# Attention and a routed expert layer on one core: copy of the summed heads ahead of an exponential, two stores ahead of the mask factors, 39 expert tiles instead of 40

### Which function is being tuned?

```python
Q, K, V = (x @ W + b).reshape(8, 512, 16, 8).transpose(0, 2, 1, 3)   # for each of Wq, Wk, Wv
scores = einsum('bhqd,bhkd->bhqk', Q, K) / sqrt(8)
val = sin(pq)*cos(pk) + sin(pk)*cos(pz) + sin(pz)*cos(pq) - threshold   # by head, query, key
mask = sigmoid(val / (temperature + 1e-6))
attn = softmax(scores + 0.3 * log(mask + 1e-6), axis=-1)
x = layernorm(x + einsum('bhqk,bhkd->bhqd', attn, V) @ Wo + bo)
logits = x @ wg.T + bg
vals, idx = top_k(logits, 2)              # weights: softmax over the two, 0 for the others
for e in range(8):
    g, u = x @ Wgate[e].T, x @ Wup[e].T
    out = out + (g * sigmoid(g) * u) @ Wdown[e].T * weights[:, e:e + 1]
x = layernorm(x + out)
```

### Which lines change?

In three places the order or the amount of work differs. In the attention loop ScalarE's copy of the summed heads stands in front of the second exponential of the second step. At the start the store of the mask factors is issued behind the stores of the first two batches, VectorE's residual of the fourth batch stands ahead of the factors, ScalarE's sines stand behind one more part, and one mask argument is three chunks later. The number of expert tiles is 39, the most that any routing of 8,192 rows to 8 experts can need, and the loops leave the last place of the last group empty.

```diff
-ET = 2 * T // TW + NE
-EB = ET * TW // P
-XR = 4
+XR = 4
+ET = (2 * T + NE * (TW - 1)) // TW
+EB = -(-ET // XR) * XR * TW // P
...
-            sp.wait_ge(S["factors_ready"], 1)
-            sp.dma_start(fac_dram, fac16[:].rearrange("p s n f t -> p s (n f) t")).then_inc(S["f_stored"], 16)
...
             for b in range(2):
                 store_parts(b)
+            sp.wait_ge(S["factors_ready"], 1)
+            sp.dma_start(fac_dram, fac16[:].rearrange("p s n f t -> p s (n f) t")).then_inc(S["f_stored"], 16)
             sp.wait_ge(S["f_stored"], 16)
             load_fac(0, 0)
...
-                if k in (4, 9):
-                    first_arg(4 + k // 9)
+                if k in (4, 12):
+                    first_arg(4 + k // 12)
...
                 for r in range(XR):
                     i = XR * g + r
+                    if peeled and i >= ET:
+                        break
...
-            loop(pe, 0, ET // XR, expert, True)
+            loop(pe, 0, (ET + XR - 1) // XR, expert, True)
             down(1, ET - 1, expert_of(ET - 1))
...
                 part0(b)
+                part1(b - 1)
                 if b == 3:
                     sines()
-                part1(b - 1)
...
                         for half in range(2):
+                            if kc == 1 and half == 1 and not (peeled and u == 0):
+                                copy_sums(u - 1, (r + 1) % 2, g, r)
                             act.wait_ge(S["st_ready"], 2 * n + half + 1)
                             A(probs[kc][:, half * 1024:(half + 1) * 1024], st[half][:], ACT.Exp, scale=TPMS
                               ).then_inc(S["exp_done"], 1)
-                            if kc == 1 and half == 1 and not (peeled and u == 0):
-                                copy_sums(u - 1, (r + 1) % 2, g, r)
...
-            for b in range(3):
+            for b in range(4):
                 rest(b)
             dve.wait_ge(S["sincos_ready"], 1)
...
-            rest(3)
             take_v(0)
```

More of the change, by code:

```diff
@@ L85, in build @@
         x1_dram = dram("first_norm", (T, H))
-        y_dram = dram("expert_rows", (2 * T + ET * TW, H))
+        y_dram = dram("expert_rows", (2 * T + EB * P, H))
         arena = sb("arena", [P, 16384])
@@ L385, in _ @@
             for r in range(XR):
-                sp.wait_ge(s2["y_scattered"][r], 32 * (ET // XR))
+                sp.wait_ge(s2["y_scattered"][r], 32 * ((ET - 1 - r) // XR + 1))
             for k in range(NT // YT):
@@ L830, in expert @@
                     silu(1, i)
-            loop(act, 0, ET // XR, expert, True)
-            y_copy(XR - 1, ET - 1)
+            loop(act, 0, (ET + XR - 1) // XR, expert, True)
+            y_copy((ET - 1) % XR, ET - 1)
             for k in range(NT // YT):
@@ L940, in expert @@
                             yo[r][:, n * H:(n + 1) * H], None).then_inc(s2["y_scattered"][r], 16)
-            loop(pool, 0, ET // XR, expert, True)
+            loop(pool, 0, (ET + XR - 1) // XR, expert, True)
             for k in range(NT // YT):
@@ L1247, in expert @@
                     h_mul(1, i)
-            loop(dve, 0, ET // XR, expert, True)
+            loop(dve, 0, (ET + XR - 1) // XR, expert, True)
             def add_up(k):
```

### What did one profiled run look like?

How to read it: one execution, slowest core, us unless ns; L and a number is a source line. 1 busy time by engine, 2 the same in 40 slices (tenths; PEclk the granted TensorE clock), 3 DMA queues, 4 the chain that set the end, 5 groups by cost and what they waited for, 6 DMA issues and landing times.

```text
span 868.0 us, 17940 instructions
## 1 busy us (share of the span) xinstructions
PE 708.2 (82%) x5188; PEld 341.7 (39%) x5189; DVE 549.6 (63%) x1199; ACT 533.7 (61%) x705; POOL 489.9 (56%) x384
## 2 busy tenths in 40 slices
PE   6676999999999999999999994734599999998700
PEld 2411222222222222222222222623498888887700
DVE  5694877787877877777777604969334343433366
ACT  5533888888888888888888767722243433333315
POOL 4572564646455564646556716107577777777562
PEclk9856999999999999999999997855799999999955
DMA  4654564232332323232232212300111211113154
GB/s 131 205 174 144 185 213 123 69 83 65 80 77 69 75 67 78 63 84 72 75 74 70 53 32 77 116 25 0 36 51 53 51 51 52 51 48 51 43 170 121
DMA packets 56246, 72.85 MB, mean 84 GB/s; under 512 B 14036, under 2 KB 37076, under 8 KB 55828
## 3 DMA queue, kind: packets, MB, share of 16 engines
q1 hardware_dynamic: 50228, 60.48, 24.4%
q0 software_dynamic: 5120, 10.50, 4.6%
q10 hardware_dynamic: 864, 1.45, 0.6%
HBM read 36.77 MB, written 18.58 MB: 64 GB/s over the span
## 4 chain that ended last, share of the span: by engine, by line
PE 64%; DVE 11%; DMA 7%; ACT 6%; issue 6%; POOL 4%; SPq 1%; ACTq 0%; POOLq 0%; DVEq 0%
PE bank L487 14%; PE bank L504 13%; PE bank L495 13%; PE bank L641 11%; PE bank L654 6%; PE bank L430 2%; ACT o_sb L767 2%; DVE wgate L1256 2%; DMA v_all<-first_norm,arena 2%; DMA fac<-mask_factors 2%; DVE arena L1187 2%; ACT arena L786 1%; POOL v_all L921 1%; DVE arena L1190 1%; DVE mask L1227 1%
## 5 line engine op out<-in xcount | busy, mean ns | idle before, releaser
L1014 DVE TENSOR_REDUCE neg_max<-bank 128x1 f32<-128x512 f32 x512 | 330.2, 686 | 104.0 <-PE bank L422 103.1
L754 ACT ACTIVATE arena<-bank 128x1024 f32<-128x1024 f32 x256 | 260.9, 1024 | 88.6 <-PE bank L495 74.9
L865 POOL TENSOR_TENSOR l_buf<-e_buf,l_buf 128x1024 f32<-128x1024 f32 x32 | 75.2, 2351 | 174.1 <-ACT e_buf L714 174.1
L422 PE MATMUL bank<-arena 48*128 48x512 bf16 x512 | 167.3, 398 | 5.0 <-DVE neg_max L1014 3.6
L504 PE MATMUL bank<-arena 50*128 50x512 bf16 x512 | 155.2, 383 | 0.0
L487 PE MATMUL bank<-arena,v_cur 128*9 128x512 f32 x1024 | 133.9, 594 | 20.4 <-ACT o_sb L767 20.2
L495 PE MATMUL bank<-mask,fold 128*64 128x512 f16 x1024 | 137.4, 388 | 8.7 <-DMA arena<-m_parts 8.1
L1227 DVE SCALAR_TENSOR_TENSOR mask<-bank,mask 128x512 f32<-128x512 f32 x80 | 55.4, 692 | 116.3 <-ACT mask L819 116.3
L641 PE MATMUL bank<-e_buf,arena 128*128 128x256 f16 x960 | 120.0, 276 | 9.9 <-DVE mask L1227 6.2
L641 PEld LDWEIGHTS bank<-e_buf,arena 128*128 x960 | 93.6, 99 | 24.5 <-issue 13.3
L819 ACT ACTIVATE mask<-bank 128x512 f32<-128x512 f32 x80 | 47.8, 597 | 88.0 <-PE bank L641 88.0
(11 more groups left out here) (178 smaller groups left out, 737.8 us busy)
## 6 DMA issues: line engine op xcount, KB each, us to landing
mask<-arena SPq DMA_DIRECT2D x128, 128.0 KB, 2.3
arena<-qk_parts SPq DMA_DIRECT2D x60, 96.0 KB
wup<-expert_rows SPq DMA_DIRECT2D x16, 256.0 KB, 3.2
arena<-qk_parts SPq DMA_DIRECT2D x60, 64.0 KB
qk_parts<-arena SPq DMA_DIRECT2D x4, 768.0 KB, 5.5
qk_parts<-wup SPq DMA_DIRECT2D x4, 768.0 KB, 5.8
head_outputs<-o_sb SPq DMA_DIRECT2D x128, 18.0 KB
arena<-qk_parts SPq DMA_DIRECT2D x68, 32.0 KB
```

The source lines that it names most:

```text
L422: mm(sm[c % 2], qs[r][0:MROW, b * L + c * P:b * L + (c + 1) * P], ks[r][0:MROW, b * L:(b + 1) * L], start=True, stop=True).then_inc(S["sm_ ...
L754: A(probs[kc][:, half * 1024:(half + 1) * 1024], st[half][:], ACT.Exp, scale=TPMS).then_inc(S["exp_done"], 1)
L865: nc.gpsimd.tensor_tensor(l_buf[:], e_buf[par][:], l_buf[:], ALU.subtract).then_inc(S["mask_sub"], 1)
L1014: V.tensor_reduce(neg_max[:, r, c16:c16 + 1], sm[c16 % 2], AX.X, ALU.max, negate=True).then_inc(S["sm_done"], 1)
```

### What were the times without the change?

| | before |
|---|---|
| time, median of 3 runs | 870.53 us (869.97 to 871.02) |
| profiled execution, its own time | 869.94 us |
| its span in the profile | 868.0 us |
| TensorE (PE) matmul busy | 708.2 us, 82% of the span |
| DVE, ACT, POOL busy | 549.6, 533.7, 489.9 us |
| share of the chain that ended last | PE 64%, DVE 11%, DMA 7%, ACT 6% |
| idle of PE before the sums (L487), put down to the copy (L767) | 20.2 us |
| PE busy, and granted clock, 300 to 500 us | 190.64 of 200 us, 1.00 |
| PE busy, and granted clock, 640 to 800 us | 150.08 of 160 us, 0.99 |
| store of one batch's parts, 768 KB | 5.5 us to land |

### Faster or slower?

The kernel now needs 2.9% less time.

| | before | changed |
|---|---|---|
| time, median | 870.54 us (869.97 to 871.02) | 845.69 us (844.04 to 846.59) |
| profiled execution, its span | 868.0 us | 844.8 us |
| first mask matmul of the attention stage starts | 75.93 us | 73.81 us |
| last sum of the attention stage starts | 520.8 us | 502.3 us |
| first transpose of the expert stage starts | 614.5 us | 596.0 us |

The ratio of the times is 0.9713 (95% interval 0.9695 to 0.973): 24.8 us faster. Between the marks of the table, the profiled executions differ by 2.1 us at the start, 16.4 us in the attention stage (444.9 to 428.5 us from the first mask matmul to the last sum), nothing in the projection and routing (93.7 us in both), 4.8 us in the expert stage (206.6 to 201.8 us) and 0.1 us the other way in the tail: 23.2 us of span.

What follows compares the result with a forecast made beforehand. The prediction took TensorE to set the attention stage's pace; 870.5 us less 18 for the copy and 4.6 for one expert tile, plus 1 lost at the start, gave 849 us, between 843 and 857.

Steps and rivals of the forecast that it cites:

- TensorE sets the pace of the attention stage and stops once a unit for the copy: Attention stage: TensorE, busy 190.6 of 200 us, regularly stops only for ScalarE's copy, 0.68 us in the shown unit.
- No new wait for ScalarE of that size: Attention loop: the second exponential slips some 0.15 us, needed about a microsecond later, so no new wait of 0.68 us.
- 18 of the possible 21 us, because ScalarE's slack shrinks: Attention stage: 0.68 us for 31 units bounds the copy's gain at 21 us; 18 taken for ScalarE's smaller slack.
- One expert tile fewer is worth 4.6 us, as TensorE is busy throughout: Expert stage: two tiles take 9.46 us between copies, so one tile on TensorE's path saves about 4.6 us.
- The start loses 1 us, because the factors wait behind two stores: Start: a 1.3 us residual, later sine and two 768 KB stores precede the factors; earlier buffers give some back; 1 us lost.
- The sum: Whole kernel: copy and tile gains less the start's loss, 870.5 - 18 - 4.6 + 1 = 849 us.
- The strongest way to end slower: Attention and start: TensorE waits as long on the second exponential, factors queue 11 us; 877 us, chance of slower 0.03.

### Why was the prediction right, and where it was not?

The forecast was 849 us (843 to 857), faster; the kernel took 845.69 us for 870.54. The main cause is the place of ScalarE's copy of the summed heads: with that copy alone put back behind the second exponential, the kernel took 864.04 us, so it is worth 18.4 of the 24.8 us; TensorE's waits for that copy, 20.2 us in 30 units, went with the new place.

- **TensorE sets the pace of the attention stage and stops once a unit for the copy: right.** It had waited 20.2 us for the copy in 30 places at a granted clock of 1.00; with the copy in front that wait is gone, and it is back, 20.2 us in 30 places, when only the copy is put back.
- **No new wait for ScalarE of that size: right.** The forecast let the second exponential slip by 0.15 us. It did not slip at all: the copy now fills the time in which ScalarE idled for 0.42 us, and the second exponential starts 1.43 us behind the first with the copy in front as it did before. The changed trace lists no wait of TensorE's matmuls on an exponential.
- **18 of the possible 21 us, because ScalarE's slack shrinks: the size was right, the reason wrong.** In a quiet unit the full gain and more is there: 13.13 us for 13.88, which over 30 units would be 22.5 us. What was lost, was lost in four places between 122 and 161 us, where TensorE now waits 5.5 us for transfers that the early units need: the mask factors, and the row maxima, which are small stores of 4 KB in SBUF that each took 2.3 us to land in the median and up to 10.2 us there. That these waits take back part of the gain was not foreseen; that 18 came out close to the measured 18.4 is luck in this respect. While each unit lost 0.75 us to the copy, the transfers came just in time: in the kernel before the same factors landed at 123.5 us and TensorE used them at 123.6. A faster stage runs into them. With the loads of 2 MB for the three expert weights and of the tokens moved to the last four units the waits fell to 0.6 us and the kernel took 841.89 us. The Trainium skill, in "DMA: Bandwidth & Descriptors", section "Queues, rings and completion order", says that on each DMA engine the descriptors of an issuing engine's ring are consumed in ring order. The trace agrees with it in part: of the two loads of factors issued 2.1 and 2.5 us behind the third weight load, one landed 1.2 us after that load, 11.0 us after its own issue; the other landed some 3 us before it, 7.0 us after its own issue. The slowest store of maxima, 10.2 us, was issued ahead of the load of the tokens, and that order does not explain it; what held it stays open.
- **One expert tile fewer is worth 4.6 us, as TensorE is busy throughout: right in kind.** With 40 tiles again the time was 3.5 us longer; in the traces the stage is 4.8 us shorter with 39 than before, and 6.3 us shorter than in the kernel with 40 again. The differences between these figures are of the size by which the early waits vary between executions (5.5 and 3.0 us with the same attention code).
- **The start loses 1 us, because the factors wait behind two stores: wrong.** The step that failed is that the two stores, put ahead of the factors' store, hold the factors up. They were issued from 15.28 us, long before the factors were ready to be stored at 25.36, where they had stood behind the factors' store until 24.03 us; so they were out of the way. The factors were stored 1.8 us later, but their loads took 1.6 to 1.7 us to land for 2.2 to 4.8, and TensorE, which had waited 0.71 us for them, no longer waited. The later batches left the queue sooner as well, and the attention stage began 0.55 to 2.1 us earlier in the profiles. In the total time that lead was not found: with the whole start put back the kernel took 844.93 us for 845.69, and with the 2 MB loads moved in both kernels 842.35 us for 841.89. The start makes no difference that these runs can tell.
- **The sum.** Undone one by one the parts cost 18.4, 3.5 and -0.8 us (copy, tile, start), 21.1 together, while the whole change brought 24.8. The kernel with the copy alone put back, which keeps tile and start, was 6.3 us faster than the kernel before, where the two undone singly come to 2.7. The interval of each ratio is about 1.5 to 2 us to either side, so these differences of 3.6 us or so may be scatter, or the parts help each other; that is not settled. The forecast's own sum, 21.5 us, was short by 3.3 us: it charged 1 us for the start that was not lost, and the rest is of the size of that scatter.
- **The strongest way to end slower, the wait moving to the second exponential and the factors late by 11 us, 877 us: neither part happened.** No wait on an exponential came, and TensorE did not wait for the first factors at all.

### What carries over to other kernels?

A copy that frees an accumulator is worth moving to the first place in its engine's program at which its data is complete, if the engine that waits for it is the one that sets the pace and the copying engine idles at that place, as ScalarE did here for 0.42 us. The row to look for is a fixed short wait of the busy engine that recurs once in every turn of a loop (0.68 us, 30 times), and its worth is about that wait times the turns. Then look at what the faster loop runs into: transfers that came just in time before, here small ones close to 2 MB loads in the same queue, gave part of it back in the turns where those loads ran (5.5 of some 22 us). And an earlier start of a stage has to be looked for in the total time: the lead of 0.55 to 2.1 us that the profiles show here did not appear there.

### What did the runs show of the hardware that was not expected?

- Behind the load of the tokens (4,096 rows of 128 fp32 values, 2 MB; 14.1 us to land) the issuing queue was held: four short stores took it 11.45 us, where four of the same took 1.41 us at 109.08. In the kernel before they took 8.43 us at this place, so this is not new, and there TensorE had no wait for the maxima behind it. Moving that load away with the three weight loads took the waits away; alone it was not tried.
- A store of 4 KB issued 1 us ahead of that 2 MB load, in the same queue, took 10.2 us to land, for 2.3 in the median; with the load moved away the same store took 3.1 us. To stand in front of the long load did not keep it short, though the weight loads were moved with that load, so that its part alone is not shown.
- Taking a wait of 0.68 us out of a unit shortened the unit by 0.75 us. The rest can be read in the timeline: without the stop the sum starts at 300.28 us, 0.07 us before the end that the profile gives for the matmul ahead of it (299.96 and 0.39 us long).
